# A fused adaLN attention and MLP block: another opening order, seven PSUM banks shared by a planner, and down pieces kept for the end

**Profile.** One profiled execution on the slowest core, in us unless ns is written; L12 is line 12 of the kernel. 1 busy time (PEld: TensorE's weight loads), 2 busy tenths in 40 slices (PEclk: granted clock), 3 DMA queues, 4 the chain that ended last, 5 costly groups with the idle time before them and its releaser, 6 DMA issues.

```text
span 1226.1 us, 19121 instructions
## 1 busy us (share of the span) xinstructions
PE 1151.8 (94%) x6720; PEld 524.6 (43%) x6720; DVE 856.7 (70%) x2252; ACT 769.1 (63%) x1583; POOL 195.1 (16%) x350
## 2 busy tenths in 40 slices
PE   5478999999999999999988999999999999999968
PEld 4222444534444443334444544453444443333437
DVE  3669787778778888872466777787877878876010
ACT  4244776387764667777665377647776466877741
POOL 4223121002110101101131142111211001011020
PEclk9688999999999999999999999999999999999999
DMA  8620050001300001100104115000310000000000
GB/s 248 73 24 1 1 66 2 9 27 28 40 2 9 27 1 39 28 1 1 32 24 47 33 51 65 2 18 1 49 17 2 9 10 1 1 2 1 10 9 18
DMA packets 32113, 31.52 MB, mean 26 GB/s; under 512 B 4369, under 2 KB 31249, under 8 KB 32017
## 3 DMA queue, kind: packets, MB, share of 16 engines
q1 hardware_dynamic: 31472, 29.77, 13.1%
q10 hardware_dynamic: 544, 0.53, 0.1%
HBM read 10.10 MB, written 4.19 MB: 12 GB/s over the span
## 4 chain that ended last, share of the span: by engine, by line
PE 80%; ACT 9%; DVE 6%; issue 2%; DMA 2%; SPq 1%; POOL 0%; DVEq 0%; ACTq 0%; POOLq 0%
PE psum L1097 20%; PE psum L1112 19%; PE psum L1081 17%; PE psum L1193 9%; ACT probs L882 4%; PE psum L1065 4%; PE psum L1067 3%; PE psum L1066 3%; PE psum L1178 2%; DMA q_stack<-neg_rows 2%; DVE scratch L957 1%; DVE row_max L953 1%; ACT xn L890 1%; PE psum L1165 1%; ACT hT L919 1%
## 5 line engine op out<-in xcount | busy, mean ns | idle before, releaser
L882 ACT ACTIVATE probs<-psum 128x512 f32<-128x512 f32 (+3 forms) x1280 | 609.1, 538 | 339.0 <-PE psum L1081 336.4
L953 DVE TENSOR_REDUCE row_max<-psum 128x1 f32<-128x512 f32 x768 | 506.1, 685 | 89.8 <-PE psum L1112 86.3
L1112 PE MATMUL psum<-k_stack,q_stack 96*128 96x512 bf16 (+3 forms) x1280 | 400.5, 355 | 8.3 <-DVE row_max L957 4.2
L1081 PE MATMUL psum<-q_stack,k_stack 98*128 98x512 bf16 (+3 forms) x1280 | 384.9, 352 | 11.4 <-DMA q_stack<-neg_rows 6.8
L957 DVE CUSTOM_DVE_ANT_0 scratch<-psum,causal 128x128 bf16<-128x128 f32 (+3 forms) x512 | 243.4, 484 | 92.4 <-PE psum L1112 88.4
L1097 PE MATMUL psum<-probs,values 128*32 128x512 f32 (+3 forms) x2560 | 301.8, 544 | 1.3 <-POOL probs L852 0.8
L852 POOL TENSOR_SCALAR_AFFINE_SELECT probs<-probs 128x256 f32<-128x256 f32 x256 | 104.7, 411 | 805.5 <-ACT probs L882 804.4
L1112 PEld LDWEIGHTS psum<-k_stack,q_stack 96*128 96x128 bf16 x1280 | 113.0, 98 | 264.4 <-DVE row_max L953 106.5
L1081 PEld LDWEIGHTS psum<-q_stack,k_stack 98*128 98x128 bf16 x1280 | 120.8, 98 | 183.6 <-ACT probs L882 96.5
L1193 PE MATMUL psum<-wdown_g,relu 128*128 128x256 f32 x512 | 130.3, 381 | 0.0
L1193 PEld LDWEIGHTS psum<-wdown_g,relu 128*128 128x128 f32 x512 | 93.9, 190 | 22.3 <-issue 2.5
(11 more groups left out here) (89 smaller groups left out, 624.7 us busy)
## 6 DMA issues: line engine op xcount, KB each, us to landing
q_stack<-part SPq DMA_DIRECT2D x96, 128.0 KB, 4.7
xs<-x SPq DMA_DIRECT2D x8, 512.0 KB, 4.3
out<-xs SPq DMA_DIRECT2D x16, 256.0 KB, 2.1
k_stack<-part SPq DMA_DIRECT2D x48, 64.0 KB, 2.7
wdown_g<-w_down SPq DMA_DIRECT2D x2, 1024.0 KB, 9.1
relu<-w_mod SPq DMA_DIRECT2D x1, 1024.0 KB, 7.9
probs<-w_up SPq DMA_DIRECT2D x1, 1024.0 KB, 10.3
relu<-w_mod ACTq DMA_DIRECT2D x1, 512.0 KB, 5.7
```

Source lines behind the costliest of these rows:

```text
L882: nc.scalar.activation(probs[:, u % PROBS, h, first:], psum[:, bank_of[step], first:], ACT.Exp, scale=SCALE).then_inc(s_exp, 1)
L953: nc.vector.tensor_reduce(to, psum[:, bank, :], AX_X, ALU.max).then_inc(s_max_free, 1)
L1081: nc.tensor.matmul(psum[:, bank_of[step], first:], k_stack[0:SHIFT_ROWS, g, slices(key_tile(c, j))], q_stack[0:SHIFT_ROWS, c % 2, GH * g + ...
L1112: nc.tensor.matmul(psum[:, bank_of[step], 0:wide], q_stack[0:ROWS, c % 2, GH * g + m, slices(i)], k_stack[0:ROWS, g, keys:keys + wide], st ...
```

**Starting point.**

| measure | value |
|---|---|
| median of 3 runs (lowest to highest) | 1228.22 us (1226.86 to 1232.93) |
| profiled execution, its span | 1227.84 us, 1226.1 us |
| TensorE matmuls busy | 1151.8 us, 94% |
| VectorE busy | 856.7 us, 70% |
| ScalarE busy | 769.1 us, 63% |
| GpSimd busy | 195.1 us, 16% |
| mean granted TensorE clock, as a share of full speed | 0.976 |
| chain that ended last | TensorE 80%, ScalarE 9%, VectorE 6%, DMA 2% |

**Task.**

```python
def reference(x, wq, wk, wv, wo, W1, b1, W2, b2, c, wmod):   # x: 2 x 2048 x 256, float32
    mod = (silu(c) @ wmod).reshape(2, 6, 1, -1)
    sa, ca, ga, sb, cb, gb = (mod[:, n] for n in range(6))
    ga, gb = (sign(g) * maximum(abs(g), 0.25) for g in (ga, gb))
    h = layernorm(x) * (1 + ca) + sa
    x = x + ga * attention(h)      # causal; 16 query heads of 16 channels, 4 key/value groups; then @ wo.T
    h = layernorm(x) * (1 + cb) + sb
    return x + gb * (relu(h @ W1 + b1) @ W2 + b2)             # 256 -> 1024 -> 256
```

**Patch.**

- The opening has another order: the first chunk's rows are normalised before the first modulation product, the second chunk's statistics and normalisation stand right after the first chunk's transposes, and the rest of the modulation, the gates and the second chunk's projections come after the first chunk's projections, in the part that the model sorts. The keys' `middle` split follows the first query half.
- The constant rows of ones of the key stack are set by VectorE at a step of the plan (`ones`) and not at the start. The DMAs that stack the first chunk's keys are issued by ScalarE, all others by SyncE as before. GpSimd begins with the conditioning vector after two of its constants, not all seven.
- Seven PSUM banks are one pool. The model hands each score tile, maximum tile and fill the bank that it expects to be free first; two fills may be open in the loop and five outside of it. VectorE waits for its own earlier result before it uses a scratch buffer of the masked maxima again.
- Of the down projection of the chunk before the last, eight pieces of sixteen leave the last round of attention: two stand after the last transposes of the output, one before the output projection, five before the last transposes of the normalised rows.

```diff
-MISC = 7
-SCORE_BANKS = (0, 1, 2)
-MAX_BANKS = (3, 4, 5)
 OUT_BANK = 6
-BEGIN_RING = (MISC,) + SCORE_BANKS
-END_RING = BEGIN_RING + MAX_BANKS
+SHARED_BANKS = (0, 1, 2, 3, 4, 5, 7)
+FILLS, FILLS_ALONE = 2, 5
...
+        self.free = {bank: 0.0 for bank in SHARED_BANKS}
+        self.bank, self.user, self.before = {}, {}, {}
...
-            when = [self.exps[-RING]] if len(self.exps) >= RING else [0]
+            when = [min(self.free.values())] + (self.exps[-RING:][:1] if len(self.exps) >= RING else [])
...
-        when = [self.drained[-1 if self.exps else -len(BEGIN_RING)] if piece == 0 else 0]
+        when = [0]
+        if piece == 0:
+            alone = not self.exps or ("values", self.units[-1]) in self.done
+            when = [self.drained[-FILLS_ALONE if alone else -FILLS], min(self.free.values())]
...
+    def hold(self, step, until):
+
+        bank = min(self.free, key=lambda n: (self.free[n], n))
+        self.bank[step], self.before[step] = bank, self.user.get(bank)
+        self.user[bank], self.free[bank] = step, until
...
-                pieces += fill("down", before, CT // 2)
+                pieces += fill("down", before, CT // 2)[:2 * MT if c < last else MT]
...
-    intro += stats("ln1", 0) + [("split", "qkv")] + fill("mod", 0, 1) + stats("xn1", 0)
-    intro += fill("xT", 0, DH) + project(0) + [("split", "up")]
-    intro += fill("mod", 0, 2)[1:] + fill("gate", 0, B) + [("gates",)] + stats("ln1", 1) + stats("xn1", 1)
-
-    begin = fill("xT", 1, DH) + maxima(0, 0) + [("negmax", 0, 0), ("maxrows", 0, 0)] + project(1)
-
-    steps = [("fill", "oT", *rounds[-1], 0)] + fill("ctxT", last, DH) + fill("wo", last, CT // 2)
-    steps += stats("ln2", last) + stats("xn2", last) + fill("hT", last, DH) + fill("up", last, MT)
-    steps += fill("down", last, CT // 2)
+    intro += stats("ln1", 0) + [("split", "qkv")] + stats("xn1", 0) + fill("mod", 0, 1)
+    intro += fill("xT", 0, DH) + [("ones",)] + stats("ln1", 1) + stats("xn1", 1)
+    intro += fill("kv", 0, 1) + fill("q", 0, 1) + [("middle", "kv", 0, 0), ("middle", "q", 0, 0)]
+    intro += fill("q", 0, DH)[DH:] + fill("v", 0, 1) + [("middle", "q", 0, 1), ("split", "up")]
+
+    begin = fill("mod", 0, 2)[1:] + fill("gate", 0, B) + fill("xT", 1, DH) + [("gates",)]
+    begin += fill("kv", 1, 1) + fill("q", 1, 1)
+    begin += maxima(0, 0) + [("negmax", 0, 0), ("maxrows", 0, 0), ("middle", "kv", 1, 0)]
+    begin += [("middle", "q", 1, 0)] + fill("q", 1, DH)[DH:] + fill("v", 1, 1) + [("middle", "q", 1, 1)]
+
+    kept = fill("down", last - 1, CT // 2)[MT:]
+    steps = [("fill", "oT", *rounds[-1], 0)] + kept[:2] + fill("ctxT", last, DH) + kept[2:3] + fill("wo", last, CT // 2)
+    steps += stats("ln2", last) + stats("xn2", last) + kept[3:] + fill("hT", last, DH)
+    steps += fill("up", last, MT) + fill("down", last, CT // 2)
     return fit(intro, begin + middle + steps)
...
-                elif splits(step) or kind == "middle":
+                elif (splits(step) or kind == "middle") and step[1:3] != ("kv", 0):
...
-            pool.wait_ge(s_const, 7)
+            pool.wait_ge(s_const, 2)
...
+            def stack_first_keys(p, written):
+
+                act.wait_ge(written, 1)
+                for r in (r for r, q in enumerate(K_PARTS) if q == p):
+                    act.dma_start(k_stack[slices(r, HD), :, slices(0, CHUNK)],
+                                  part[p][P // 2:P, DH, :]).then_inc(s_stack[DH], DMA)
...
+                    if step == ("middle", "kv", 0, 0):
+                        stack_first_keys(1, s_mid)
+                    elif step == ("middle", "q", 0, 0):
+                        stack_first_keys(2, s_lo)
...
+                    if c == 0:
+                        stack_first_keys(0, s_hi)
...
-            nc.vector.memset(k_stack[ROWS:SHIFT_ROWS, :, :].bitcast(F32), pair_of_ones).then_inc(s_const, 1)
...
+                        wait_past(dve, s_max_free, n - RING + 1)
...
+                elif kind == "ones":
+                    nc.vector.memset(k_stack[ROWS:SHIFT_ROWS, :, :].bitcast(F32), pair_of_ones).then_inc(s_ones, 1)
...
-            pe.wait_ge(s_const, 7)
+            pe.wait_ge(s_const, 6)
...
+                        if (c, g) == (0, 0):
+                            pe.wait_ge(s_ones, 1)
```

More of the change, by code:

```diff
@@ L145, in __init__ @@
         self.exps, self.frees = [], []
-        self.drained = [0.0] * len(BEGIN_RING)
+        self.drained = [0.0] * FILLS_ALONE
+        self.free = {bank: 0.0 for bank in SHARED_BANKS}
+        self.bank, self.user, self.before = {}, {}, {}
     def get(self, *key):
@@ L174, in ready @@
             _, c, g, m, i, k = step
-            when = [self.frees[-RING]] if len(self.frees) >= RING else [0]
+            when = [min(self.free.values())] + (self.frees[-RING:][:1] if len(self.frees) >= RING else [])
             if (m, i, k) == (0, 0, 0):
@@ L181, in ready @@
         if kind == "maxrows":
-            return max(self.get("neg"), self.frees[-RING])
+            return max(self.get("neg"), self.frees[-RING], min(self.free.values()))
         if kind == "ln2":
@@ L228, in take @@
         kind = step[0]
-        ready = self.ready(step) if kind not in ("load", "load_raw", "load_mod", "load_back", "split", "gates", "scale") else 0
+        ready = self.ready(step) if kind not in ("load", "load_raw", "load_mod", "load_back", "split", "ones", "gates", "scale") else 0
         if kind == "scores":
@@ L234, in take @@
             probs = self.exps[-1]
+            self.hold(step, probs)
             if j >= CT * local(c) and h % 2:
@@ L248, in take @@
             self.frees.append(self.on_dve(busy, self.on_pe(0.423 * width, ready)))
+            self.hold(step, self.frees[-1])
         elif kind == "negmax":
@@ L276, in take @@
             done = self.on_pe(cost, ready)
+            last = (*step[:4], PIECES.get(what, 1) - 1)
+            if piece == 0:
+                self.hold(last, float("inf"))
+            self.bank[step] = self.bank[last]
+            if piece == 0:
+                self.before[step] = self.before[last]
             if not ends(step):
                 return
-            bank = self.pe
+            bank = self.pe + 500
             if what in ("xT", "hT"):
@@ L295, in take @@
             self.drained.append(bank)
+            self.free[self.bank[step]] = bank
 def fit(first, plan):
@@ L319, in fit @@
         model.take(fitted[-1])
-    return first + fitted
+    return first + fitted, model.bank, model.before
 def make_plan():
@@ L454, in at @@
         return self.base + self.upto[step] + plus
[L457 to L483, removed]
 def adaln_block(nc, x, w_q, w_kv, w_o, w_up, b_up, w_down, b_down, cond, w_mod, out):
-    plan = make_plan()
-    bank_of, user_before = assign_banks(plan)
+    plan, bank_of, user_before = make_plan()
     place = {step: n for n, step in enumerate(plan)}
@@ L635, in adaln_block @@
         s_const = sem("constants_ready")
+        s_ones = sem("shift_rows_of_keys_ready")
         s_cleared = sem("constants_cleared")
```

**Outcome.** Run time went down by 1.7%.

The changed kernel took 1206.72 us as a median of 4 runs (1204.69 to 1208.03), beside 1228.45 us for the kernel before on the same chip: a ratio of 0.9828 with a 95% interval of 0.9803 to 0.9853, or 21.7 us less. The forecast was 1217 us, 1209 to 1224.

The account below looks back on a forecast made before the run. Outside its two ends the kernel was taken as bound by TensorE, busy 59.59 of 60 us from 1100 to 1160 us. Sum: 1228.2 - 7.5 (end) - 3.5 (opening), banks 0, = 1217 us, range 1209 to 1224.

Parts of the forecast that it names:

- The shared banks: PSUM banks in the attention loop: they change no amount of work, and with the loop at 99% they give 0.
- The kept down pieces: Last attention round and end: eight of sixteen down pieces leave the round and return in later gaps, net about 7.5 us.
- the five in the wait for the normalised rows: Tail: five pieces, about 5.2 us, fit into the 6.48 us wait of the transposes and cost nothing.
- The eight pieces: Last attention round: at 1.08 us per piece of four matmuls, about 8.2 us of TensorE work leaves.
- the 0.7 allowed: Last attention round: ScalarE rises from 73% to about 85%, still not the limit; 0.7 us is lost to it.
- The three pieces: Tail: two before the context's transposes, about 2.0 us, one before the output projection, 1.0 us; together about 1.8 us delay.
- the clock: Tail: the five pieces' work should keep up the clock, granted at 0.52 from 1190 to 1200 us, worth 2 us.
- The opening: Kernel start: waits of 12.84 and 5.65 us are attacked, little of their 18.5 us counted on; 3.5 us gained.
- The reasons given for counting on little: Opening: memset precedes second chunk's statistics, ScalarE normalises before evicting first keys, gate steps precede first maxima; most of the gap refills.
- the forecast's strongest other side: Opening and loop: first keys 6 us late and TensorE waiting about 1% on banks, about 1234 us; chance of slower 0.05.
- a loop that stalls on misjudged banks: Attention loop: banks handed out by a model's clock, not the real one, make TensorE wait about 1%.
- its price: Opening: the memset of ones, 4.33 us, stands on VectorE ahead of the second chunk's statistics.

**Why the prediction was wrong in size.**

The direction was right, and the time fell 10 us below the forecast, outside the range. The main cause of the measured gain is one to which the forecast gave nothing: the PSUM banks.

**The shared banks: forecast 0, measured about 13 us.** This is the step that failed: "The shared banks change no amount of work; with the loop at 99% I give them 0." The first half holds, since busy times hardly moved. The second half took 59.59 busy of 60 us, from a stretch near the end, for the whole loop. Between the first copy of the output and the last but one TensorE was idle for 24.6 us in the kernel before, and for 17.6 in the changed one. From 629 to 652 us, where the first chunk of the second sequence is worked off, the kernel before has TensorE busy 16.21 of 23 us:

```profile
629.00:652.00 23.00, 16.21 (x97) 8.64 (x100) 14.36 (x58) 14.37 (x32) 10.51 (x15) 0.96 0.53 69
```

No engine is near its limit there. Rounds of the first chunks are short, and the fills, that is projections, transposes and MLP pieces, of neighbouring chunks crowd into them, one after the other through one bank. A wait for that bank is up to 1.7 us long, 6.7 us in all, and the scores that the plan puts behind it wait with it. The matmuls for the row maxima wait another 4.6 us for their three banks. In the changed kernel 0.6 and 0.8 us of these waits are left. With the banks and model of before put back into the changed kernel it took 1219.4 us, 12.7 us more; with the shared banks alone put into the kernel before, it took 1214.6 us, 12.8 us less. TensorE's clock is no rival for that: at the same mean granted clock, 0.982, the changed kernel took 1204.7 us and the one with the banks of before 1216.5 and 1219.2.

How the 13 us divide is shown in part. With seven shared banks, but in the plan only one fill begun and not yet emptied at a time, the kernel took 1210.8 us, and with two, 1206.7 us: about 4 us come from the second open fill. With a bank of their own for fills, one at a time, and six banks shared by scores and maxima it took 1216.2 us. There the waits for the fill bank came back to 6.1 us, but TensorE's whole idle time grew by only 1.4 us, and the first three rounds after the first copy of the output ran at a clock of 0.85 and not 0.98 and took 3.8 us longer. So the remaining 8.6 us come with fills, maxima and scores that take any bank, but how much comes from each is not shown.

The Trainium skill, page "Perfetto Trace Analysis", section "Matmuls", advises that independent matmul groups rotate through different PSUM banks, so that emptying one overlaps with the next group's matmuls. The trace agrees: the queries' first projection in the stretch above, which waited 1.38 us until VectorE had read the keys' result out of the one bank, has no wait with shared banks.

Each of these kernels also has its steps sorted anew by the model, so what a freed wait gives and what the order that follows from it gives can't be told apart here.

**The kept down pieces: forecast 7.5 us (its terms add up to 7.7), measured 2 to 5.** Moving the pieces out worked as forecast, and the five in the wait for the normalised rows cost nothing, but the other terms were off. The eight pieces were priced at 8.2 us, from rows of about 1.03 us for one; TensorE's busy time in the last round fell by 7.1, and five pieces in a row took 4.48 us, 0.9 each. TensorE's idle time there rose by 0.8 us, close to the 0.7 allowed; 0.6 of it is the wait for a masked tile just ahead of the last product with the values, 1.03 us where 0.46 stood before. So the round gained 6.3 us. The three pieces put ahead of the context's transposes and the output projection delayed the chain by 2.6 us and not 1.8: the transposes of the normalised rows start 16.4 us after the output's last copy instead of 13.8. Here the forecast left out the clock. TensorE waited 1.03 and 0.80 us just before these pieces, and then the clock fell, to 0.59 from 1157 to 1160 us: the first two pieces took 3.04 us, where the forecast had 2.0, and the context's transposes 1.61, where they took 1.06 before at full clock. With one open fill the clock stayed at 1.00 there, and the end gave back 1.1 us and not 1.8. Behind the transposes of the normalised rows the clock brought 0.8 us and not 2: from their start to the end of the kernel 33.2 us passed instead of 34.0. The transposes kept it, at 1.06 for 1.94 us, but behind them TensorE waited again, and the first up-projections ran at the lower clock once more. Net 6.3 - 1.8 = 4.5 us in the two traces; with all pieces put back into the last round the kernel was 2.3 us slower by the medians.

**The opening: forecast 3.5 us, measured 4.6 us by the first scores.** The reasons given for counting on little held. ScalarE did evict the first keys later, at 27.62 instead of 20.78 us, behind the memset and the second chunk's normalisation: one half of the forecast's strongest other side, the first keys 6 us late, happened; the other half, a loop that stalls on misjudged banks, didn't. The late keys didn't decide the end, since the work that used to stand behind the first keys (modulation, gates, the second chunk's transposes) was done in that wait, and the transfer of the first row maxima was issued at 57.98 instead of 61.63 us. With the memset moved behind the second chunk's statistics the first scores came 4.2 us earlier and the kernel took 1199.3 us, which confirms its price. What is left of the 21.7 us when 12.7 for the banks and 2.3 for the pieces are taken off, about 7 us, is more than the 4.6. With the banks of before put back, the lead over the kernel before grows from 4.1 us at the first copy of the output to 7.2 at the second chunk's first copy. In that stretch TensorE's busy time is 3.5 us shorter, its idle time 0.4 us longer, and its clock 1.00 where the kernel before had 0.93. So about 3 us of the rest is the clock in these two traces. Whether the new opening brings that about was not run by itself, and runs of one kernel differ by 3 us and more.

**What to carry to other kernels.**

A mean of 99% in one stretch says nothing about the short stages: look at the windows in which no engine is busy, and read there which instruction empties the buffer that the next one waits for. A matmul that waits for the evacuation of something it doesn't need is waiting for a bank. Take the price of a piece from many in a row, not from the row of one. When work is moved into a gap, price both sides: what the gap's chain is delayed by, and whether the stretch that it leaves can really run faster.

**What the runs showed of the hardware.**

VectorE's first gate step, the same instruction on the same data, took 2.38 us before and 0.68 us after. Before, it ran beside GpSimd's long subtraction; after, that subtraction overlapped one of VectorE's subtractions instead, which took 1.62 us, where the median of its kind is 0.69. From the timeline of the kernel before:

```profile
27.84 4.51 POOL L839 TENSOR_TENSOR wup<-probs,wup 128x2048 fp32r<-128x2048 f32 x1 [0.39 <-ACT wup L902]
...
30.51 2.38 DVE L1004 TENSOR_SCALAR relu<-gate 128x1024 f32<-128x1024 f32 x1 [4.04 <-ACT gate L934]
```

And after:

```profile
37.14 4.52 POOL L833 TENSOR_TENSOR wup<-probs,wup 128x2048 fp32r<-128x2048 f32 x1 [0.64 <-ACT wup L903]
...
42.73 0.68 DVE L1013 TENSOR_SCALAR relu<-gate 128x1024 f32<-128x1024 f32 x1
```

The subtraction's own line up to 60 us after (minimum, median and maximum in ns, first and last start in us):

```profile
L1057 DVE TENSOR_TENSOR h_part<-hT,h_part x4: 679/694/1618, 14.1 to 42.1; 128x512 fp32r<-128x512 f32 x4
```

Both slow instructions of VectorE ended 0.5 us after GpSimd's subtraction did (32.89 after 32.35 us, 42.20 after 41.66), as if they had waited for it. Not every pair does this: in the kernel before, a subtraction of VectorE's that reads PSUM took its usual 0.69 us, from 24.61, beside another subtraction of GpSimd's, from 23.77 to 24.93. No run tests which pairs do. And three DMAs that ScalarE issues for the first keys keep it from computing for 2.03 us, the idle time ahead of its next activation at 30.23 us: a second queue is not free when the engine that issues it is on the path.
